# Nine-layer block on one core: projections, residual updates and layer norms of the neighbouring attention calls placed inside the running one

## The chip, the cores and the metric

One core of one Trainium2 chip runs the whole program in one launch. The metric is the device time of that launch in microseconds (us); the kernel before is timed in three runs. One further execution was recorded by the profiler, and all rows below are from it. The engines are TensorE (PE; PEld is its weight load), VectorE (DVE), ScalarE (ACT), GpSimd (POOL) and SyncE (SP), which here only issues DMAs.

## The reference, cut to what matters

The input x holds two batches (b0, b1) of 1024 tokens with 256 channels. It goes through a chain of layers; the five attention layers all have the same frame: layer norm (partly modulated by a condition vector), projection, attention with 16 heads of 16 channels, output projection, and an addition to x, partly with a gate.

```python
x = _L0(x, ctx, cond)      # cross attention over 77 context tokens
x = _L1(x, cond, ctx)      # self attention (1024 keys), cross attention, GELU MLP
x = _L2(x, cond, ctx)      # windows of 128 tokens (rolled by 64), top-16 cross attention, SwiGLU
x = _L3(x, cond, bank)     # three experts with a router
# one attention layer, per batch:
h = _ln(x) * (1 + scale) + shift
q, k, v = split(h @ w_qkv + b_qkv)        # cross: k, v from ctx
o = softmax(q @ k.T / 4) @ v              # 16 heads
x = x + gate * (o @ w_o + b_o)
```

## The kernel before, in words

The program is a chain of calls, named by layer and batch: x0 (cross), s1 (self), x1 (cross), the MLP m1, w2 (windows), t2 (top-16 cross), the MLP m2, and moe. Each has a call for b0 and one for b1. `schedule` writes the order of the stages once, and each engine walks that same list with its own part of every stage. The two batches don't depend on each other, so the projections of b1 stand ahead of the output projection of b0.

Between two attention calls n and n+1 the list has these stages. **turn**: 16 transposes on TensorE (L612) bring the normalized tokens `xn` into channel order, ScalarE evacuates them twice (L989), VectorE makes the low half of the f16 pair (L1291). **proj**: q and k (four pieces of 12 matmuls for self and windows, two for cross, L518), ScalarE writes the high half (L955), VectorE the low half (L1250), SP stores both to `scratch` in DRAM and loads them back in the row layout of the scores (L1794, L391); v (two pieces) goes to `vs` by VectorE. **post**: the output projection (two pieces), VectorE adds the result to x (L1424, or L1433 and L1435 where there is a gate). **norm**: statistics of the call n+2 on VectorE (L1272, L1277), the reciprocal deviation on GpSimd (L1662), and the scaling to `xn`: for the eight norms of the list `relaxed` on GpSimd (L1668), and VectorE then takes the statistics at the start of the next call (`norms_ahead`); otherwise on VectorE (L1284). After each norm GpSimd adds the output bias into x (L1685). GpSimd also clears two rows of `qs` ahead of every call (L1696, L1697).

An attention call has a first pass (L653, or L661 for 77 keys) whose row maxima VectorE takes (L1324, L1326); they are transposed (L673) and come back as a row of `qs` by DMA. Then there is a loop of steps: scores (L707), Exp on ScalarE (L1041), values (L734), and for each pair of heads VectorE normalizes the output (L1386 to L1395) and SP packs it into `ht`. The loop has 128 steps for self and 16 for the others. The first pass runs ahead by a fixed lead and then stands between the steps. In t2 VectorE finds the top 16 scores of each row instead of a maximum.

First pass, turned maxima and scores share three PSUM slots of two banks, in turn:

```python
elif k == "third":
    k = (0, 1, 3)[turn_of[0]]
    turn_of[0] = (turn_of[0] + 1) % 3
```

Work between calls takes four slots in turn instead. TensorE executes in program order; a matmul into a slot waits until ScalarE or VectorE has read that slot's last content.

Of the kernel before, what the change touches and what calls it, by code (L numbers as in the profile page):

```python
# [78 lines left out]
def schedule(stop):  # L79

    calls = []
    for name in ("x0", "s1", "x1", "m1", "w2", "t2", "m2", "moe"):
        calls += [(name, b) for b in range(B)]
        if name == stop:
            break
    ln = {name: d["ln"] for name, d in (*ATT.items(), *MLP.items())}
    ln["moe"] = 7  # L90
    out = [("prep",)]

    def norm(n, stage):
        if n < len(calls):
            out.append((stage, ln[calls[n][0]], calls[n][1]))

    def proj(n):
        if n < len(calls) and calls[n][0] in ATT:
            name, b = calls[n]
            if b == 0 and ATT[name]["kind"] in ("cross", "top"):  # L100
                out.append(("ckv", name))
            out.append(("proj", name, b))

    def body(n):
        name, b = calls[n]
        if name == "moe":


            parts = [(b_, r) for b_ in range(B) for r in range(2)] if b == 0 else []
            for i, (b_, r) in enumerate(parts):  # L110
                out.extend(("hidden3", b_, r, j) for j in range(4 if i else 0, 7))
                if r == 0:
                    out.append(("probs3", b_))
                out.append(("experts3", b_, r))
                for stage, js in (("routed3", (0, 1)), ("gated3", (2, 3))):
                    if i + 1 < len(parts):
                        out.extend(("hidden3", *parts[i + 1], j) for j in js)
                    out.append((stage, b_, r))
            return
        if name in ATT:  # L120
            out.append(("attn", name, b))
        else:
            out.append(("up", name, b))
            norm(n + 1, "turn")
            out.append(("down", name, b))

    norm(0, "norm")
    out.append(("mods", 0))
    norm(0, "turn")
    proj(0)  # L130
    if len(calls) > B:
        out.append(("mods", 1))
    norm(1, "norm")
    body(0)
    norm(1, "turn")
    for n in range(len(calls)):
        nxt = calls[n + 1] if n + 1 < len(calls) else None
        proj(n + 1)
        if calls[n][0] in ATT:
            out.append(("post", *calls[n]))  # L140
        if calls[n] == ("x0", B - 1) and len(calls) > B:
            out.append(("mods", 2))
        norm(n + 2, "norm")
        if nxt == ("moe", 0):
            out.append(("prep3", "keys"))
        first = nxt and nxt[0] == "moe"
        if first:
            norm(n + 2, "turn")
        if nxt == ("moe", 0):
            out.extend([("scores3", b) for b in range(B)] + [("prep3", "values")]  # L150
                       + [("evidence", b) for b in range(B)] + [("router", b) for b in range(B)])
        if nxt:
            body(n + 1)
        if nxt and not first and nxt[0] not in MLP:
            norm(n + 2, "turn")
    return out
# [1808 lines left out]
```

## Time and profile before

| what | value |
|---|---|
| time, median of three runs | 1858.94 us (1858.2 to 1859.6) |
| profiled execution: time, span | 1860.17 us, 1858.4 us |
| mean granted TensorE clock | 0.802 of full speed |
| TensorE, VectorE, ScalarE, GpSimd busy | 72%, 67%, 37%, 28% of the span |
| DMA | 81.71 MB, mean 44 GB/s |

The busy shares are means over stretches with different limits. The rows below are therefore taken by stretch: a call reaches from its first first-pass matmul on TensorE to its last value matmul, and a gap from there to the next call's first matmul. A granted clock of 1.0 stands for 2.4 GHz, one of 0.5 for 1.2 GHz; a value between is a mean over both.

### The profile page before, as it was taken

Reading aid. Unit: us, or ns where it says so; the run is one execution under the profiler, and the core shown is the slowest. Engines: PE = TensorE matmul, PEld = TensorE weight load, DVE = VectorE, ACT = ScalarE, POOL = GpSimd, SP = SyncE. Lnnn points to the kernel's source line nnn. Section 1 sums busy time; section 2 is a strip of 40 time slices with the busy share of each in tenths; the row PEclk is TensorE's granted clock in tenths of the full one; section 3 lists DMA queues with packets and bytes.
Section 4 is the critical chain, followed back from the end, with each engine's and each line's share of the span. In section 5 each row is a group of like instructions: output and inputs, shape, how many; then the busy total and the mean of one; then the engine's idle time right before and its main releaser. Section 6 shows DMA issues by size and latency. Waiting matters only on the chain. (4 is left out here: it accounts for less than half of the span.)

```text
span 1858.4 us, 25370 instructions
## 1 busy us (share of the span) xinstructions
PE 1341.5 (72%) x9073; PEld 699.1 (38%) x9073; DVE 1253.6 (67%) x3124; ACT 679.0 (37%) x820; POOL 526.3 (28%) x388
## 2 busy tenths in 40 slices
PE   2676867777677786778876664545447998999996
PEld 2432611112311113325554443323324556655565
DVE  8567388884788856675537466996997875434443
ACT  0243125666156673244423241331332211334431
POOL 6344025001030003332306452763762700000000
PEclk9765769999789997658996766556557999799998
DMA  5422601000500003311043613003003200000000
GB/s 174 117 59 53 138 10 55 7 7 9 114 4 7 7 7 84 83 34 31 1 91 80 137 31 74 1 9 71 1 10 111 80 1 12 1 1 12 12 13 12
DMA packets 57854, 81.71 MB, mean 44 GB/s; under 512 B 18557, under 2 KB 29058, under 8 KB 57474
## 3 DMA queue, kind: packets, MB, share of 16 engines
q1 hardware_dynamic: 43906, 55.09, 11.6%
q10 hardware_dynamic: 10272, 13.47, 4.1%
q0 software_dynamic: 3552, 11.54, 2.1%
q8 instruction: 73, 1.20, 0.3%
q14 instruction: 51, 0.42, 0.1%
HBM read 52.05 MB, written 17.25 MB: 37 GB/s over the span
## 5 line engine op out<-in xcount | busy, mean ns | idle before, releaser
L1041 ACT ACTIVATE area<-psum 128x1024 f32<-128x1024 f32 (+1 forms) x352 | 346.0, 1028 | 371.8 <-PE psum L707 312.9
L1324 DVE TENSOR_REDUCE mhalves<-psum 128x2 f16<-128x1024 f32 x256 | 307.0, 1224 | 37.9 <-PE psum L653 32.2
L734 PE MATMUL psum<-area,vs 128*32 128x512 f32 (+1 forms) x1408 | 232.2, 740 | 9.9 <-ACT area L1041 5.3
L707 PE MATMUL psum<-qs,ks 49*128 49x512 f16 (+1 forms) x640 | 139.4, 447 | 67.2 <-DVE mhalves L1324 25.5
L1660 POOL TENSOR_SCALAR vare<-mv 128x8 f32<-128x8 f32 x16 | 4.0, 248 | 588.5 <-DVE mv L1277 524.9
L653 PE MATMUL psum<-ks,qs 49*128 49x512 f16 x512 | 108.4, 423 | 74.1 <-ACT area L1041 49.6
L518 PE MATMUL psum<-ht,wm 128*128 128x512 f16 x576 | 133.4, 394 | 14.3 <-ACT area L1065 8.4
L695 PE MATMUL psum<-identf,vs 128*77 128x128 f32 x256 | 63.7, 428 | 99.1 <-POOL vs L1724 99.1
L707 PEld LDWEIGHTS psum<-qs,ks 49*128 49x128 f16 (+1 forms) x640 | 32.0, 104 | 260.6 <-issue 117.2
L1696 POOL MEMSET qs<- 1x4096 uint32 x10 | 35.0, 3504 | 329.0 <-PE psum L707 312.2
L1326 DVE TENSOR_REDUCE m<-psum 128x8 f16<-128x616 f32 (+1 forms) x96 | 88.2, 934 | 47.7 <-PE psum L661 46.9
L518 PE MATMUL psum<-wm,area 128*128 128x256 f16 (+1 forms) x904 | 112.8, 286 | 6.2 <-DVE area L1564 2.4
L661 PE MATMUL psum<-ks,qs 49*128 49x77 f16 (+1 forms) x1024 | 57.6, 262 | 69.3 <-ACT area L1036 22.3
L1250 DVE SCALAR_TENSOR_TENSOR area<-psum,cols,area 128x1024 f16<-128x1024 f32 (+1 forms) x34 | 37.9, 1123 | 102.7 <-ACT area L955 102.7
L518 PE MATMUL psum<-ht,wa 128*128 128x512 f16 x336 | 86.7, 423 | 27.7 <-issue 27.7
L518 PEld LDWEIGHTS psum<-wm,area 128*128 128x128 f16 (+1 forms) x904 | 95.5, 106 | 20.4 <-DVE area L1564 2.7
L518 PE MATMUL psum<-wa,ht 128*128 128x256 f32 (+1 forms) x512 | 95.3, 346 | 9.1 <-issue 5.4
L695 PEld LDWEIGHTS psum<-identf,vs 128*77 128x77 f32 x256 | 51.6, 246 | 124.4 <-POOL vs L1724 124.4
L518 PE MATMUL psum<-ks,area 128*128 128x256 f16 x672 | 82.7, 281 | 11.7 <-issue 6.7
L518 PEld LDWEIGHTS psum<-ht,wm 128*128 128x128 f16 x576 | 57.5, 101 | 88.9 <-issue 17.7
L518 PEld LDWEIGHTS psum<-wa,ht 128*128 128x128 f32 (+1 forms) x512 | 81.0, 160 | 22.7 <-issue 10.1
L1542 DVE TENSOR_TENSOR area<-onorm,area 128x512 f16<-128x512 f32 x56 | 38.8, 693 | 74.2 <-ACT area L1111 74.2
(207 smaller groups left out, 2428.9 us busy)
## 6 DMA issues: line engine op xcount, KB each, us to landing
scratch<-area SPq DMA_DIRECT2D x28, 512.0 KB, 5.3
ht<-onorm SPq DMA_DIRECT2D x288, 32.0 KB, 2.0
...
```

The costliest lines, as they stand in the source:

```text
L518: mm = pe.matmul(dst, lhs, rhs, start=(i == 0), stop=(i == len(pairs) - 1))
L653: mm = pe.matmul(sl[k][:, j * 512:(j + 1) * 512], qs[lo:lo + HALF, p, t * P:(t + 1) * P], ks[lo:lo + HALF, 2 * p + j, n * 512:(n + 1) * 51 ...
L661: mm = pe.matmul(sl[k][:, j * 512 + t4 * nk:j * 512 + (t4 + 1) * nk], qs[lo:lo + HALF, p, t * P:(t + 1) * P], ks[lo:lo + HALF, 2 * p + j, ...
L695: mm = pe.transpose(sl[k][0:S, lo:lo + P], src[:, j, t4, :], identf[:, :])
L707: mm = pe.matmul(sl[k][0:nk, j * 512:(j + 1) * 512], ks[lo:lo + HALF, 2 * p + j, at_:at_ + nk], qs[lo:lo + HALF, p, qh * 512:(qh + 1) * 51 ...
L734: mm = pe.matmul(o[32 * c:32 * c + 32, :], vs[0:nk, vt, 2 * p + j, :], e[qh][0:nk, j, :], start=(kt == 0), stop=(kind != "self" or kt == T ...
L1041: act.activation(pr[0:nk, n % RP, :], src[0:nk, :], ACT.Exp, scale=SCALE).then_inc(free(("s", a, b, i)), 1)
L1250: dve.scalar_tensor_tensor(out=st[:, j % 2, 1, 0:n], in0=src[:, 0:n], scalar=cols[:, col:col + 1], in1=st[:, j % 2, 0, 0:n], op0=ALU.add, ...
L1324: dve.tensor_reduce(mhalves[:, p % 2, n, :, t:t + 1], src, AX.X, ALU.max, negate=True).then_inc(free(("p1", a, b, p, u)), 1)
L1326: dve.tensor_reduce(m16[:, p % MP, :, 4 * u:4 * u + 4], src[:, :, 0:4 * nk].rearrange("p j (q s) -> p j q s", q=4), AX.X, ALU.max, negate= ...
L1542: dve.tensor_tensor(hid3[:, 1, ch, :], hid32[:, ch % 2, :], hid3[:, 0, ch, :], ALU.subtract).then_inc(sem("low"), mark("low", "moe", b, r, ...
L1696: pool.memset(v[ROWM:ROWM + 1, :], 0)
```

## The change

The stages are cut into pieces (one per slot), and a plan `BESIDE` puts pieces of the neighbouring calls at numbered steps of the running attention call: the post of the call before, norm and scale of the call after, its turn, its projections, and the loads of its first half of heads (`in`). All of them take slots of the ring of three. The steps of the plan are the same on all engines. Only the turns and projections of x0 b0 and w2 b0, and the posts of x1 b1 and t2 b1, stay outside.

VectorE scales the tokens for six of the eight norms of `relaxed`; only the two of s1 stay on GpSimd. To make room, the layout of k is halved, v has two buffers with 17 columns for each head, and scratch areas move. The rows that GpSimd cleared are brought by DMA from a row of zeros in DRAM (`zrow`). All loads of q and k are now on SP's queue; before, those of the second eight heads (m = 1) were on ScalarE's. The modulations `mods1` move from ahead of x0 b0 into it, and `mods2` from ahead of s1 b0 into it (from step 80).

```diff
+    cross = dict(post=2, norm=4, turn=(8, 1), proj=(10, 1), load=14)
+    self_ = dict(post=2, norm=5, turn=(20, 2), proj=(26, 4), load=72)
+    top = dict(post=1, norm=3, turn=(6, 1), proj=(8, 1), load=12)
+
+    def chain(t, a, b, norm, before=None):
+        runs = []
+        if before:
+            runs.append((t["post"], 1, post_pieces(*before)))
+        runs.append((t["norm"], 1, [("norm", *norm), ("scale", *norm)]))
+        runs.append((*t["turn"], turn_pieces(*norm)))
+        if a:
+            runs += [(*t["proj"], proj_pieces(a, b)), (t["load"], 1, [("in", a, b, 0)])]
+        return runs
+
+    early = dict(norm=1, turn=(5, 1), proj=(7, 1), load=13)
+    BESIDE.clear()
+    BESIDE.update({
+        ("x0", 0): spread(*chain(early, "x0", 1, (0, 1)), (10, 2, [("mods", 1), ("weights", "ada2")])),
+        ("x0", 1): spread(*chain(dict(cross, load=15), "s1", 0, (1, 0), ("x0", 0))),
+        ("s1", 0): spread(*chain(self_, "s1", 1, (1, 1), ("x0", 1)), (10, 1, [("weights", "x0")]), (80, 8, [("mods", 2), ("weights", "m1")])),
+        ("s1", 1): spread(*chain(self_, "x1", 0, (2, 0), ("s1", 0))),
+        ("x1", 0): spread(*chain(cross, "x1", 1, (2, 1), ("s1", 1)), (9, 1, [("weights", "s1")])),
+        ("x1", 1): spread(*chain(cross, None, None, (3, 0), ("x1", 0))),
+        ("w2", 0): spread(*chain(early, "w2", 1, (4, 1))),
+        ("w2", 1): spread(*chain(dict(cross, load=15), "t2", 0, (5, 0), ("w2", 0))),
+        ("t2", 0): spread(*chain(top, "t2", 1, (5, 1), ("w2", 1))),
+        ("t2", 1): spread(*chain(top, None, None, (6, 0), ("t2", 0))),
+    })
...
+def post_pieces(a, b):
+    return [("post", a, b, g) for g in range(2)]
...
+def spread(*runs):
+
+    out = {}
+    for first, apart, pieces in runs:
+        for n, s in enumerate(pieces):
+            out.setdefault(first + apart * n, []).append(s)
+    return out
...
-        relaxed = [s for s, following in zip(sched, sched[1:]) if s[0] == "norm" and following[0] == "attn" and following[1] != "t2"]
+        relaxed = [s for s in inside if s[0] == "norm" and s[1] == 1]
...
+        def ring_of(*s):
+
+            return "third" if s in inside else None
...
                     if qh and i > 1:
                         values(i - 3)
+                    for s in BESIDE[a, b].get(i, ()):
+                        run[s[0]](*s[1:])
                 values(len(steps) - 2)
...
-                if norms_ahead:
-                    ln(*norms_ahead.pop())
...
-                if m == 0:
-                    stack_in(sp, t, a, b, m, n)
...
+            def bring(a, b, m):
+
+                if ATT[a]["kind"] in ("self", "win"):
+                    stack_in(sp, "k", a, b, m, L)
+                elif b == 0:
+                    stack_in(sp, "k", a, "c", m, B * S)
+                stack_in(sp, "q", a, b, m, L)
...
+                if per == 2:
+                    pack(HP - 2)
+                following = [s for s in inside if s[0] == "in" and call_before(*s[1:3]) == (a, b)]
+                for s in following:
+                    bring(*s[1:3], 1)
+                pack(HP - 1)
```

TensorE in x1 b0, steps 1 to 4, before (L707 scores, L661 first pass, L673 turned maxima, L734 values):

```order
L707 MATMUL psum<-qs,ks 77x512 x2
L661 MATMUL psum<-ks,qs 128x77 x8
L673 MATMUL psum<-identh,m 16x128
L707 MATMUL psum<-qs,ks 77x512 x2
L661 MATMUL psum<-ks,qs 128x77 x8
L707 MATMUL psum<-qs,ks 77x512 x2
L661 MATMUL psum<-ks,qs 128x77 x8
L673 MATMUL psum<-identh,m 16x128
```

The same place in the changed kernel (L747 scores, L701 first pass, L713 turned maxima, L776 values; L556 is the accumulation of every projection, here the post of s1 b1):

```order
L747 MATMUL psum<-qs,kreg 77x512 x2
L701 MATMUL psum<-kreg,qs 128x77 x8
L713 MATMUL psum<-identh,m 16x128
L556 MATMUL psum<-wa,ht 128x256 x8
L747 MATMUL psum<-qs,kreg 77x512 x2
L701 MATMUL psum<-kreg,qs 128x77 x8
L776 MATMUL psum<-area,vreg 32x512 x4
L556 MATMUL psum<-wa,ht 128x256 x8
L747 MATMUL psum<-qs,kreg 77x512 x2
```

The two pieces of the post stand between the scores of neighbouring steps; before, both stood in the gap behind s1 b1. The turn pieces and projections of x1 b1 stand likewise between steps 8 and 12.

VectorE in x1 b0, steps 3 to 7 of the changed kernel (L1359 row maxima, L1373 turned maxima, L1419 to L1428 normalizing, L1305 and L1310 statistics, L1320 scaling):

```order
L1359 TENSOR_REDUCE m<-psum 128x2x4
L1373 COPY mt<-psum 16x128
L1424 STREAM_TRANSPOSE area<-psum 128x512
L1427 RECIPROCAL rec<-area 128x16
L1428 TENSOR_TENSOR area<-area,rec 128x16x16
L1305 BN_STATS stats<-x 128x6 x8
L1310 BN_AGGR mv<-stats 128x2 x8
L1359 TENSOR_REDUCE m<-psum 128x2x4
L1419 STREAM_TRANSPOSE onorm<-area 128x512
L1320 TENSOR_SCALAR xn<-x,mv,cols 128x256 x8
L1359 TENSOR_REDUCE m<-psum 128x2x4
```

The statistics moved from the start of the call to its fifth step, and the eight instructions of the scaling are new on this engine.

SP ahead of w2 b0, before (L1794 stores to DRAM, L391 loads of the first eight heads, L1817 rows of maxima):

```order
L1794 DMA scratch<-area 128x2x1024
L391 DMA qs<-scratch 16x4x1024 x6
L1794 DMA scratch<-area 128x2x1024
L391 DMA ks<-scratch 16x4x1024 x6
L1794 DMA scratch<-area 128x2x1024 x2
L1817 DMA qs<-mt 1x8x128 x10
```

The same place in the changed kernel (L1822 stores, L425 loads, L429 rows of zeros, L1849 rows of maxima):

```order
L1822 DMA scratch<-kreg 128x2x1024 x4
L425 DMA kreg<-scratch 16x4x1024 x6
L425 DMA qs<-scratch 16x4x1024 x6
L429 DMA qs<-zrow 1x4096 x2
L425 DMA kreg<-scratch 16x4x1024 x6
L425 DMA qs<-scratch 16x4x1024 x6
L429 DMA qs<-zrow 1x4096 x2
L1849 DMA qs<-mt 1x8x128 x10
```

All loads stand behind the fourth store now, and those of the second eight heads are in the same queue.

## Rows read from the trace of the kernel before

Each line of a window holds its start and end, its length, the busy time of PE, PEld, DVE, ACT and POOL, the granted clock, the DMA share and GB/s. A line of a timeline holds start, duration, engine, line, operation, number, and the idle time before it with what ended it.

**Rows 1.** Windows over four calls: x1 b0, s1 b0, t2 b0, w2 b0.

```profile
718.96:760.31 41.35, 30.72 (x232) 9.04 (x232) 32.89 (x67) 15.89 (x16) 27.45 (x24) 0.50 0.29 72
...
236.34:449.39 213.05, 151.15 (x1034) 30.76 (x1032) 175.11 (x189) 125.19 (x128) 41.59 (x40) 0.92 0.06 17
...
1142.32:1262.07 119.75, 53.22 (x320) 31.91 (x320) 112.44 (x818) 35.93 (x48) 83.78 (x54) 0.50 0.07 15
...
971.57:1021.51 49.94, 30.31 (x520) 21.66 (x520) 37.60 (x65) 17.23 (x17) 31.66 (x31) 0.60 0.41 93
```

**Rows 2.** Windows over the eight gaps between attention calls, columns as above.

```profile
118.72:144.02 25.30, 17.20 (x76) 11.35 (x72) 10.42 (x14) 6.72 (x6) 3.69 (x2) 0.83 0.33 82
...
186.31:236.34 50.03, 43.28 (x220) 32.26 (x216) 18.07 (x32) 9.06 (x8) 3.70 (x2) 0.77 0.61 135
...
449.39:482.32 32.93, 27.59 (x148) 17.55 (x144) 13.71 (x14) 8.95 (x8) 4.26 (x2) 0.90 0.45 98
696.14:718.96 22.82, 17.39 (x92) 12.23 (x88) 13.10 (x15) 6.55 (x8) 4.26 (x2) 0.98 0.43 98
...
760.31:786.47 26.16, 17.45 (x76) 11.97 (x72) 10.61 (x14) 6.00 (x6) 3.90 (x2) 0.83 0.36 81
...
1021.51:1062.25 40.74, 28.00 (x151) 18.80 (x144) 17.38 (x19) 9.92 (x12) 22.43 (x20) 0.83 0.56 136
1111.14:1142.32 31.18, 21.54 (x99) 14.43 (x88) 16.18 (x22) 7.50 (x8) 4.45 (x2) 0.82 0.37 86
...
1262.07:1287.18 25.11, 17.29 (x76) 11.41 (x72) 12.88 (x15) 6.72 (x6) 1.74 (x1) 0.82 0.35 79
```

**Rows 3.** Groups by line and form, TensorE: the first pass of self.

```profile
L653 PE MATMUL psum<-ks,qs 49*128 49x512 f16 x512 | 108.4, 423 | 74.1 <-ACT area L1041 49.6 <-DVE mhalves L1324 22.0 <-DVE onorm L1433 1.4
```

**Rows 4.** Timeline of VectorE: last transposes of x0 b1, s1 b0, w2 b0.

```profile
190.74 0.71 DVE L1386 STREAM_TRANSPOSE onorm<-area 128x512 f32<-128x512 f32 x1 [0.35 <-DMA ht<-onorm]
...
451.19 0.71 DVE L1386 STREAM_TRANSPOSE onorm<-area 128x512 f32<-128x512 f32 x1
...
1029.04 0.71 DVE L1386 STREAM_TRANSPOSE onorm<-area 128x512 f32<-128x512 f32 x1 [0.93 <-DMA ht<-onorm]
```

**Rows 5.** Timeline of VectorE at t2 b0's start: statistics and scaling.

```profile
1141.70 2.71 DVE L1272 BATCH_NORM_STATS2 stats<-x 128x6 f32<-128x256 f32 x8
...
1147.37 2.67 DVE L1284 TENSOR_SCALAR xn<-x,mv,rstd 128x256 f32<-128x256 f32 x8 [2.28 <-POOL rstd L1662]
```

**Rows 6.** Timeline of TensorE in three gaps: turn, projections, posts, modulation.

```profile
449.56 1.97 PE L612 MATMUL psum<-identf,xn 128*128 128x128 f32 x16
456.60 13.14 PE L518 MATMUL psum<-ht,wa 128*128 128x512 f16 x48 [5.07 <-issue]
469.57 12.47 PE L518 MATMUL psum<-wa,ht 128*128 128x256 f16 x80
...
776.22 7.07 PE L518 MATMUL psum<-wa,ht 128*128 128x256 f32 x32
...
219.99 1.17 PE L518 MATMUL psum<-silc,wm 128*128 128x2 f32 x10
```

**Rows 7.** Groups by line and form, VectorE: low halves, gated addition.

```profile
L1250 DVE SCALAR_TENSOR_TENSOR area<-psum,cols,area 128x1024 f16<-128x1024 f32 x28 | 36.0, 1284 | 102.7 <-ACT area L955 102.7
...
L1435 DVE TENSOR_TENSOR x<-onorm,x 128x1024 f32<-128x1024 f32 x20 | 24.5, 1225 | 0.7
```

**Rows 8.** GpSimd's scaling by form; timelines of VectorE and GpSimd at 16.9 us.

```profile
L1668 POOL TENSOR_SCALAR xn<-x,mv,rstd 128x256 f32<-128x256 f32 x64 | 78.5, 1227 | 6.4
...
16.89 7.09 DVE L1173 TENSOR_SCALAR area<-area,mv,rstd 77x256 f32<-77x256 f32 x1 [1.57 <-POOL rstd L1616]
...
16.92 6.92 POOL L1622 MEMSET ks<- 1x8192 f16 x1
```

**Rows 9.** Timeline of SP's queue ahead of w2 b0.

```profile
964.55 2.65 SPq L391 DMA_DIRECT2D ks<-scratch  x6
967.24 0.94 SPq L1794 DMA_DIRECT2D scratch<-area  x2
```

More of the change, by code:

```diff
@@ L76 @@
 LN_MOD = {0: ("ssq", 0, 2), 1: ("mod1", 2, 0), 3: ("mod1", 8, 6), 4: ("ada2", 2, 0), 5: ("ada2", 8, 6), 6: ("ada2", 14, 12)}
[L79 to L155, printed above, removed]
@@ new lines, in proj_pieces, with turn_pieces @@
+def proj_pieces(a, b):
+    both = ATT[a]["kind"] in ("self", "win")
+    keys = [] if both or b else [("ckv", a, m) for m in range(CC)] + [("ckvv", a)]
+    return keys + [("proj", t, a, b, m) for t, m in split_order(a)] + ([("projv", a, b, g) for g in range(2)] if both else [])
+def turn_pieces(i, b):
+    return [("turn", i, b, c) for c in range(CC)]
+def post_pieces(a, b):
[6 more added lines that the diff above has]
+    return out
@@ L156, in schedule, with in_order @@
+def in_order(sched):
+    out = []
+    for s in sched:
+        out.append(s)
+        if s[0] == "attn":
+            plan = BESIDE[s[1:]]
+            out += [piece for step in sorted(plan) for piece in plan[step]]
     return out
@@ L202, in build @@
     seen, count, ring, turn_of = {}, {}, [0], [0]
-    sched = schedule(stop)
-    stages = [s[0] for s in sched]
+    plan_beside()
+    sched = schedule()
+    flat = in_order(sched)
+    inside = [s for plan in BESIDE.values() for pieces in plan.values() for s in pieces]
     with ExitStack() as ctx:
@@ L922, in gated3, with nothing @@
                     mm.then_inc(sem(f"full{k}"), 1)
-            run = {"prep": prep, "mods": mod_stage, "ckv": ckv, "norm": lambda i, b: None, "turn": ln, "proj": proj, "attn": attn, "post": post,
+            def nothing(*_):
+                pass
+            run = {"prep": prep, "mods": mod_stage, "ckv": ckv, "ckvv": ckvv, "norm": nothing, "scale": nothing, "turn": ln, "proj": proj,
+                   "projv": projv, "in": nothing, "weights": nothing, "attn": attn, "post": post,
                    "up": lambda m, b: mlp(m, b, False),
@@ L1407, in attn @@
                         normalize(p - 1, i % per - 2)
+                    for s in BESIDE[a, b].get(i, ()):
+                        run[s[0]](*s[1:])
                 for q in (HP - 2, HP - 1) if per == 2 else (HP - 1,):
@@ L1435, in update, with post @@
                     dve.tensor_tensor(xs, tmp, xs, ALU.add).then_inc(sem("xu"), mark("xu", s, b, r))
-            def post(a, b):
-                for g in range(2):
-                    update(a, b, g, ATT[a]["gate"])
+            def post(a, b, g):
+                update(a, b, g, ATT[a]["gate"])
             def mlp(m, b, lowering):
@@ L1585, in gated3, with nothing @@
                 dve.wait_ge(sem("xu"), at("xu", "moe", b, 2 * r + 1))
-            run = {"prep": prep, "mods": mod_stage, "ckv": ckv, "norm": ln, "turn": turn, "proj": proj, "attn": attn,
+            def nothing(*_):
+                pass
+            run = {"prep": prep, "mods": mod_stage, "ckv": ckv, "ckvv": ckvv, "norm": ln, "scale": scale, "turn": turn, "proj": proj,
+                   "projv": projv, "in": nothing, "weights": nothing, "attn": attn,
                    "post": post, "up": lambda m, b: mlp(m, b, False),
@@ L1922, in _ @@
                 run[s[0]](*s[1:])
-            if "probs3" not in stages:
-                last = next(s for s in reversed(sched) if s[0] in ("attn", "down"))
-                for b in range(B):
-                    for r in range(2):
-                        sp.wait_ge(sem("xu"), at("xu", last[1], b, r))
-                sp.dma_start(out_v, x[:]).then_inc(sem("stored"), mark("stored", "all", by=16))
             sp.wait_ge(sem("stored"), at("stored", "all"))
```

447 lines of the change are left out of this document (225 added, 222 removed).

## The prediction

> **What bounds the kernel now.** I read the windows first, then the groups by line, then the timelines of single engines. The windows show two kinds of limits. Inside a call the loop of steps sets the pace: in x1 b0 VectorE is busy 32.89 of 41.35 us and TensorE 30.72 at a granted clock of 0.50, in s1 b0 VectorE 175.11 of 213.05 and TensorE 151.15 at 0.92, in t2 b0 VectorE 112.44 of 119.75 [rows 1]. In the self call no engine is full: the first pass waits 49.6 us for ScalarE's Exp and 22.0 us for VectorE's reduces [rows 3], each time for a slot of the ring. Between calls nothing overlaps with a loop: the eight gaps sum to 25.30 + 50.03 + 32.93 + 22.82 + 26.16 + 40.74 + 31.18 + 25.11 = 254.3 us, and in them VectorE works only 112 us [rows 2]. The change empties the gaps and fills the calls. So the question is what a piece costs inside a call.
>
> **What the gaps give.** Of 254.3 us I take out mods2, from 219.99 [rows 6] to the start of s1 b0 at 236.34 [rows 1], 16.4 us: it moves into s1 b0 as one block on TensorE and costs about the same there. 237.9 us are left. VectorE's last normalization still has to end before the next reduces: 190.74 + 0.71 - 186.31 = 5.1 us after a cross call, 2.5 after self, 8.2 after windows [rows 2, 4]; t2 is put with self, whose instructions it shares. That is 3 x 5.1 + 2 x 2.5 + 2 x 8.2 + 2.5 = 39.2 us, which stay. In t2 the statistics and the scaling stand ahead of the first search, from 1141.70 to 1150.04 [rows 5], while the products begin at 1142.32 [rows 1]: 7 us of it go, twice 14. In s1 the statistics, 1147.37 - 2.28 - 1141.70 = 3.4 us [rows 5], leave the start of two calls, where reduces queue behind them: 6.8. In cross calls they lie in the wait for the rows of maxima; I count 0 (at most 3.4 each, 20 for six).
>
> **What the new queue costs.** Before w2 b0 the four loads and stores are interleaved; the last load of k is issued at 967.2 and the first matmul comes at 971.6, 4.4 us later [rows 1, 9]. Now 12 loads and 2 rows of zeros stand behind the last store, issued until 968.2. At 2.65 / 6 = 0.44 us each that makes 968.2 + 6.2 + 4.4 = 978.8, 7.2 us later. For s1 b0 the loads are called at the last step of x0 b1: 12 x 0.44 + 4.4 = 9.7 us, of which VectorE's tail hides 5.1, so 4.6 are lost. At x0 b0 the same queueing costs some 4 us, and about as much comes back because VectorE no longer clears q and k and no clearing by GpSimd holds it: 0, plus or minus 4. The second halves' loads also stand ahead of the last pack on SP. The next post waits for that pack, and behind the post on TensorE wait the scores; but the post stands at step 2, and 14 x 0.44 = 6.2 us of issues have passed by then, so I count 0.
>
> Together 237.9 - 39.2 + 14 + 6.8 - 7.2 - 4.6 = 207.7 us are to be had. Against that stands the price of the pieces.
>
> **The price of the pieces.** By VectorE's time: a norm 3.4 and a scaling 2.7 [rows 5], a turn piece 1.23 (a subtraction of the size of the addition), a projection piece 1.28, a v piece 1.23, a post piece 2.45 with gate and 1.23 without [rows 7]. By TensorE's time at full clock: two turn pieces 1.97, the two post pieces 7.07, so 3.5 each, a v piece (12.47 - 7.07) / 2 = 2.7 [rows 6]; a projection piece moves as many columns as a v piece, so 2.7 too (its row, 13.14 / 4 = 3.3, holds the rise of the clock). At half clock all are taken twice as long.
>
> For x0 b0, x0 b1, x1 b0, x1 b1, w2 b0, w2 b1 that gives VectorE 11.2, 16.0, 16.1, 11.1, 16.2, 16.1 us and TensorE at full clock 7.4, 25.2, 14.4, 9.0, 18.2, 15.4 (x0 b1: two posts, two turn pieces, four projections, two v pieces = 7.0 + 2.0 + 10.8 + 5.4; the others likewise). For s1 b0 and s1 b1 it is 16.0 and 16.1 on VectorE, 25.2 and 15.4 on TensorE, for t2 b0 and t2 b1 16.1 and 13.5 on VectorE, with TensorE idle for half of the call.
>
> VectorE's sum is 148.4. That is the bound from below: all of TensorE's work hides. The larger of both engines at full clock gives 11.2 + 25.2 + 16.1 + 11.1 + 18.2 + 16.1 = 97.9 for the six cross and window calls, 25.2 + 16.1 for s1, 29.6 for t2: 168.8 us. The self calls run at 0.92 [rows 1], so their part holds. In the six others the clock is the question. x1 b0 has 0.50 throughout [rows 1], while the gaps with dense projections have 0.77 to 0.98 [rows 2]. At half clock the six calls' TensorE work is twice 89.6 = 179.2 us. Against it stand at least 41.35 - 30.72 = 10 us of idle TensorE in each, 60 in all: 119 if all of it is filled, and the sum is 190. If none is filled it is 250, the bound from above. I take the middle of 168.8 and 190, 179.4: posts and turns stand between small matmuls and find the half clock, but four to six dense projection pieces in a row are what raised the clock in the gaps.
>
> The Trainium skill ("TensorE: Matmul & The Clock Gate", Part 1) says that the gate is set by how busy TensorE has lately been. By that, fuller calls would run at the higher level and the sum would be 168.8; x1 b0, with TensorE busy three quarters of its time at 0.50, speaks against it.
>
> **VectorE instead of GpSimd for six scalings.** Each costs VectorE 2.7 us (in the sums above) instead of 8 x 1.227 = 9.8 us on GpSimd [rows 8], which was hidden in a call. The earlier turn needs it: at 9.8 us plus the bias addition, GpSimd's chain would reach step 8 late. The gain is no term of its own.
>
> **The sum.** 207.7 - 179.4 = 28.3 us less than the profiled 1860.2, so 1831.9; the median of the runs shown is 1.2 below the profiled one, which makes 1831 us.
>
> **Rivals.**
> *TensorE's half clock stays, and the ring leaves its idle time unfilled* (slower). Place: the six cross and window calls. A post piece then takes 7 us at step 2, and behind it wait the scores, Exp and the values. It decides at 179.2 - 136.8 = 42 us: if less than that of the 60 us of idle time is filled, the change loses (136.8 is 207.7 less s1's and t2's 70.9). With half filled it is 1860.2 + 149 + 70.9 - 207.7 = 1872, with nothing filled 1903. For it: 0.50 in all cross calls at three quarters busy, and the waits for slots in [rows 3], which pieces with two readers in turn lengthen. Against it: nothing else of TensorE's lies on VectorE's path. The Trainium skill ("TensorE: Matmul & The Clock Gate", A second HAM failure mode: psum-queue depth-cycling) describes such short waits for slots as a cause of the falling clock.
> *The pieces lift the clock of the whole calls.* The price is 168.8, and the loops' own work shortens: in x1 b0 VectorE's 32.89 us and the wait at the start remain, I estimate 4 us for each of six calls. 1860.2 - 38.9 - 24 = 1797. For it: the gaps at 0.77 to 0.98 [rows 2]. Against it: x1 b0 at 0.50 [rows 1].
> *Only VectorE's time counts.* TensorE's and ScalarE's work hides in the waits: 1860.2 - (207.7 - 148.4) = 1801, and 1789 if most of mods2 hides too. For it: s1 b0, where TensorE idles for 62 us. Against it: program order on TensorE, where a piece of 2.7 us fits in no single wait.
> *GpSimd holds VectorE's scaling.* One scaling by VectorE took 7.09 us while GpSimd's memset took 6.92 [rows 8], eight of such size 2.67 when nothing ran there [rows 5]. Were each of six held for one bias addition of 4.5 us, the gain would shrink to 1 us: 1859, no change. Against it: the bias addition follows the scaling in its dependences. The Trainium skill ("GPSIMD Engine Reference", Specifications) says that both engines share an SBUF interface; the row agrees.
>
> **Chances.** The forecast (1815 to 1855) 0.44, half clock unfilled 0.24, higher clock 0.14, VectorE's time alone 0.12, GpSimd 0.06. The range from 1793 to 1874 leaves out most of VectorE's best case and the worse half of the half clock. A measurement of this kernel tells 0.2%, 3.7 us, from no change: faster 0.68, same 0.07, slower 0.25.
>
> **What would show it.** Right: gaps of 3 to 10 us between last values and next first pass; x0 b1 some 25 to 30 us longer, x1 b0 16 to 20, t2 b0 16; s1 b0 some 40 with mods2; w2 b0 beginning 7 us later than its projections did; the clock in cross calls above 0.6 from step 10 on. Wrong: cross calls 30 us longer at 0.50 (half clock), calls hardly longer than VectorE's added time, scalings of 5 us and more, or a first matmul that waits for q over 10 us at s1 b0.

## The result and the profile after

The changed kernel takes 1958.81 us (median of four runs, 1952.94 to 1964.51) against 1858.57 us: 1.054 of the time before, with a 95% interval of 1.051 to 1.057. It is 100 us slower; forecast were 1831 us, and the range ended at 1874.

The windows over calls of the changed kernel (columns as in [rows 1]): x0 b0, s1 b0, s1 b1, x1 b0, w2 b0, t2 b0.

```profile
72.02:139.13 67.11, 47.69 (x320) 23.79 (x320) 40.05 (x85) 22.25 (x22) 16.31 (x15) 0.66 0.21 52
...
245.16:508.14 262.98, 203.66 (x1248) 62.41 (x1248) 185.88 (x211) 134.97 (x136) 39.01 (x39) 0.87 0.17 39
508.07:754.58 246.51, 181.17 (x1124) 44.59 (x1120) 186.74 (x211) 132.62 (x136) 6.45 (x3) 0.87 0.09 19
754.52:825.18 70.66, 45.46 (x308) 20.92 (x304) 45.26 (x85) 21.65 (x22) 15.83 (x15) 0.68 0.23 57
...
1046.31:1125.77 79.46, 52.01 (x632) 32.69 (x632) 51.27 (x81) 26.82 (x29) 37.86 (x40) 0.68 0.37 91
...
1236.60:1368.69 132.09, 63.48 (x392) 40.48 (x392) 123.04 (x827) 42.41 (x54) 78.86 (x52) 0.64 0.12 26
```

Against [rows 1], x1 b0 grew from 41.4 to 70.7 us, s1 b0 from 213.1 to 263.0, w2 b0 from 49.9 to 79.5, t2 b0 from 119.8 to 132.1. Over all ten calls the growth is 282.5 us. In x1 b0 TensorE's busy time grew by 14.7 us and VectorE's by 12.4; their sum, 27.1, is nearly the whole growth of 29.3. That TensorE's growth equals the full-clock price of the prediction (14.4) is a coincidence: the granted clock rose from 0.50 to 0.68, the pieces took 20.9 us (L556 16.9, the transposes of L652 3.9), and the call's own matmuls took some 6 us less than before.

The windows over the gaps that are left (the other two are closed):

```profile
139.13:151.05 11.92, 0.25 (x4) 0.00 (x0) 2.87 (x7) 0.00 (x0) 0.00 (x0) 0.59 0.96 270
231.90:245.16 13.26, 0.24 (x4) 0.00 (x0) 4.58 (x9) 0.00 (x0) 0.00 (x0) 0.68 0.96 152
825.18:832.75 7.57, 0.24 (x4) 0.00 (x0) 3.18 (x7) 0.00 (x0) 0.00 (x0) 0.50 0.77 133
1125.77:1140.82 15.05, 0.24 (x11) 0.00 (x0) 2.67 (x6) 0.00 (x0) 0.00 (x0) 0.56 0.87 125
1222.17:1236.60 14.43, 0.24 (x11) 0.00 (x0) 4.12 (x9) 0.00 (x0) 0.00 (x0) 0.66 0.55 118
1368.69:1371.44 2.75, 0.25 (x4) 0.00 (x0) 0.07 (x1) 0.00 (x0) 0.00 (x0) 0.50 0.75 95
```

The gaps fell from 254.3 us [rows 2] to 65. In them VectorE works 17.5 us and TensorE 1.5, and the DMA engines are busy for 55 to 96% of the time. 282.5 - 189.3 + 4.5 (the stage of the MLP) = 97.7 us is the loss of the profiled executions, within 0.2 us.

How a piece stands in a call is best seen at the two post pieces of x1 b0. TensorE's timeline:

```profile
767.80 0.44 PE L701 MATMUL psum<-kreg,qs 49*128 49x77 f16 x8 [0.58 <-ACT area L1075]
...
768.71 5.65 PE L556 MATMUL psum<-wa,ht 128*128 128x256 f32 x16 [0.27 <-ACT area L1075]
774.29 0.41 PE L747 MATMUL psum<-qs,kreg 49*77 49x512 f16 x2
774.54 0.30 PE L701 MATMUL psum<-kreg,qs 49*128 49x77 f16 x8
774.77 1.07 PE L776 MATMUL psum<-area,vreg 77*32 77x512 f32 x8
775.77 3.72 PE L556 MATMUL psum<-wa,ht 128*128 128x256 f32 x16
779.42 0.41 PE L747 MATMUL psum<-qs,kreg 49*77 49x512 f16 x2
...
782.78 0.35 PE L701 MATMUL psum<-kreg,qs 49*128 49x77 f16 x8 [1.32 <-DVE m L1359]
```

VectorE in the same microseconds:

```profile
768.28 0.80 DVE L1359 TENSOR_REDUCE m<-psum 128x8 f16<-128x616 f32 x1 [0.65 <-PE psum L701]
769.00 0.20 DVE L1373 COPY mt<-psum 16x128 f16<-16x128 f16 x1
774.40 1.22 DVE L1465 TENSOR_TENSOR kreg<-psum,gates 128x1024 f32<-128x1024 f32 x1 [5.20 <-PE psum L556]
775.66 1.23 DVE L1467 TENSOR_TENSOR x<-kreg,x 128x1024 f32<-128x1024 f32 x1
776.80 0.79 DVE L1359 TENSOR_REDUCE m<-psum 128x8 f16<-128x616 f32 x1
779.53 1.23 DVE L1465 TENSOR_TENSOR kreg<-psum,gates 128x1024 f32<-128x1024 f32 x1 [1.93 <-PE psum L556]
```

While TensorE computes the first piece, VectorE waits 5.20 us: it has no other products to reduce, since at most three slots hold products and the next first-pass product stands behind the piece in TensorE's order. When the piece is done, VectorE empties it for 2.5 us, and the reduce that the loop needs comes behind that (776.80, its product was ready at 774.8). After the second piece it is TensorE that waits 1.32 us for the reduce. From the first-pass product at 767.80 to the third one behind it at 782.78 it takes 15.0 us. Before, a pair of steps in x1 b0 took 4.5 us, so three some 6.8; TensorE's first pass there:

```profile
735.09 0.47 PE L661 MATMUL psum<-ks,qs 49*128 49x77 f16 x8
...
736.91 0.47 PE L661 MATMUL psum<-ks,qs 49*128 49x77 f16 x8
...
739.61 0.47 PE L661 MATMUL psum<-ks,qs 49*128 49x77 f16 x8
```

### The profile page after: what moved, and what is told of

It reads as the page before. It is cut to its first block and busy times, and to the rows that moved or that the text cites. A ratio compares the mean times of both kernels' runs of the same rounds, so it can differ in the third digit from the quotient of the medians.

```text
span 1956.2 us, 25301 instructions
## 1 busy us (share of the span) xinstructions
PE 1344.5 (69%) x9073; PEld 697.0 (36%) x9073; DVE 1248.4 (64%) x3167; ACT 679.0 (35%) x820; POOL 402.0 (21%) x320
## 5 line engine op out<-in xcount | busy, mean ns | idle before, releaser
L776 PE MATMUL psum<-area,vreg 128*32 128x512 f32 (+1 forms) x1408 | 218.6, 698 | 9.4 <-ACT area L1075 6.6
L747 PE MATMUL psum<-qs,kreg 49*128 49x512 f16 (+1 forms) x640 | 136.6, 436 | 77.0 <-DVE mhalves L1357 27.0
L693 PE MATMUL psum<-kreg,qs 49*128 49x512 f16 x512 | 112.4, 440 | 69.7 <-ACT area L1075 33.2
L556 PE MATMUL psum<-wa,ht 128*128 128x256 f32 (+1 forms) x512 | 121.2, 402 | 38.0 <-DVE kreg L1465 21.5
L556 PE MATMUL psum<-ht,wm 128*128 128x512 f16 x576 | 131.8, 391 | 14.2 <-ACT area L1101 8.2
L701 PE MATMUL psum<-kreg,qs 49*128 49x77 f16 (+1 forms) x1024 | 55.0, 254 | 111.6 <-DMA qs<-zrow 80.1
L1359 DVE TENSOR_REDUCE m<-psum 128x8 f16<-128x616 f32 (+1 forms) x96 | 87.7, 930 | 61.6 <-PE psum L701 61.2
L747 PEld LDWEIGHTS psum<-qs,kreg 49*128 49x128 f16 (+1 forms) x640 | 31.6, 101 | 261.7 <-issue 110.0
L556 PEld LDWEIGHTS psum<-wa,ht 128*128 128x128 f32 (+1 forms) x512 | 95.7, 192 | 67.6 <-issue 50.1
L556 PE MATMUL psum<-ht,wa 128*128 128x512 f16 x336 | 95.0, 444 | 18.4 <-DVE ht L1326 13.3
L556 PE MATMUL psum<-wm,area 128*128 128x256 f16 x864 | 100.6, 277 | 4.4 <-DVE area L1595 2.4
L735 PE MATMUL psum<-identf,vreg 128*77 128x128 f32 x256 | 49.8, 359 | 72.3 <-POOL vreg L1743 48.2
L652 PE MATMUL psum<-identf,xn 128*128 128x128 f32 x256 | 53.5, 369 | 56.3 <-DVE xn L1320 23.9
L556 PEld LDWEIGHTS psum<-wm,area 128*128 128x128 f16 x864 | 85.8, 100 | 16.6 <-DVE area L1595 2.7
L556 PE MATMUL psum<-kreg,area 128*128 128x256 f16 x672 | 81.7, 279 | 11.7 <-issue 6.7
L701 PEld LDWEIGHTS psum<-kreg,qs 49*128 49x128 f16 x1024 | 39.4, 123 | 139.9 <-DMA qs<-zrow 85.6
L556 PEld LDWEIGHTS psum<-ht,wm 128*128 128x128 f16 x576 | 57.2, 100 | 87.5 <-issue 11.1
```

The lines of the kernel that those rows point to most:

```text
L556: mm = pe.matmul(dst, lhs, rhs, start=(i == 0), stop=(i == len(pairs) - 1))
L652: mm = pe.transpose(sl[k][:, t * P:(t + 1) * P], xn[:, t, c * P:(c + 1) * P], identf[:, :])
L693: mm = pe.matmul(sl[k][:, j * 512:(j + 1) * 512], qs[lo:lo + HALF, p, t * P:(t + 1) * P], ks[lo:lo + HALF, p, n * 512:(n + 1) * 512], star ...
L701: mm = pe.matmul(sl[k][:, j * 512 + t4 * nk:j * 512 + (t4 + 1) * nk], qs[lo:lo + HALF, p, t * P:(t + 1) * P], ks[lo:lo + HALF, p, at_:at_ ...
L735: mm = pe.transpose(sl[k][0:S, lo:lo + P], src[:, j, t4, :], identf[:, :])
L747: mm = pe.matmul(sl[k][0:nk, j * 512:(j + 1) * 512], ks[lo:lo + HALF, p, at_:at_ + nk], qs[lo:lo + HALF, p, qh * 512:(qh + 1) * 512], star ...
```

## The experiments

Three theories were compared. SUM: in a call a piece costs TensorE's time plus that of the engine that empties its slot. MAXIMUM: the step of the prediction, the larger of both counts. QUEUE: the loss lies in the loads on SP. SCALING stands for VectorE's scaling as such. Ratios are to the time before.

**Fewer matmuls in the projections.**

```diff
-                    mm = accumulate3(sl[k][:, n * 512:(n + 1) * 512],
-                                     [(hl(w, c, slice(lo, lo + P)), hl(hts[:, b], c, slice(n * 512, (n + 1) * 512))) for c in range(CC)])
+                    mm = accumulate(sl[k][:, n * 512:(n + 1) * 512], [(w[:, 0, 0, lo:lo + P], hts[:, b, 0, 0, n * 512:(n + 1) * 512])])
...
-                    mm = accumulate3(sl[k][:, t * C:(t + 1) * C],
-                                     [(hl(hts[:, b], c, slice(lo, lo + P)), hl(w, c, slice(2 * C, 3 * C))) for c in range(CC)])
+                    mm = accumulate(sl[k][:, t * C:(t + 1) * C], [(hts[:, b, 0, 0, lo:lo + P], w[:, 0, 0, 2 * C:3 * C])])
```

> The changed kernel, but each projection and v piece has 2 or 4 short sums of one matmul instead of 6 (one sixth of the matmuls; the other products are left out, so q, k and v are wrong). 28 such pieces stand inside calls, each 2.7 us of TensorE at full clock, so 2.25 less. SUM (inside a call a piece costs TensorE's time plus the time of the engine that empties its slot): 28 x 2.25 = 63 us less, and some 10 more from the 8 pieces outside, about 1885. MAXIMUM (the two engines overlap, only the larger counts): only x0 b1, s1 b0 and w2 b0 have more TensorE than VectorE, 9 + 9 + 2 = 20 us less and 10 outside, about 1930. QUEUE (the loss is in the loads that stand behind the packs on SP): no change inside, about 1950.

1907.47 us, ratio 1.026 (1.024 to 1.028): 51 us less than the changed kernel, halfway between SUM's 73 and MAXIMUM's 30. The calls lost 47 us, where SUM has 63 and MAXIMUM 20. By call, w2 b0 lost 13.5 us (SUM 13.5, MAXIMUM 2), and x1 b0, s1 b1, w2 b1 and x0 b0 lost 4.8, 4.9, 4.3 and 3.6 (SUM 4.5, MAXIMUM 0); s1 b0 lost 9.8 (13.5 and 9). x0 b1 lost only 5.2 (13.5 and 9) and t2 b0 nothing (4.5 and 0). The two calls without such pieces, x1 b1 and t2 b1, moved by 0.3 and 0.4. Why x0 b1 kept most of its time isn't shown: its clock fell from 0.68 to 0.57, but x1 b0 and w2 b0, which fell to 0.60, lost the full amount.

**Less of VectorE's low halves.**

```diff
+                dve.memset(kreg[:, 4096:6144], 0.0)
...
-                dve.scalar_tensor_tensor(out=st[:, j % 2, 1, 0:n], in0=src[:, 0:n], scalar=cols[:, col:col + 1], in1=st[:, j % 2, 0, 0:n],
+                w = 64
+                dve.scalar_tensor_tensor(out=st[:, j % 2, 1, 0:w], in0=src[:, 0:w], scalar=cols[:, col:col + 1], in1=st[:, j % 2, 0, 0:w],
```

> The changed kernel, but VectorE writes 64 of 1024 columns of each low half of q and k (the rest is left at zero). 22 pieces in calls lose 1.28 - 0.15 = 1.13 us of VectorE each. SUM: 25 us less, and 3 more outside, about 1931. MAXIMUM: TensorE is the larger in the calls with most of the pieces, so at most 8 us less, about 1950. QUEUE: no change, 1958.

1937.09 us, ratio 1.042 (1.040 to 1.044): 21.7 us less, where SUM has 28 and MAXIMUM at most 8. MAXIMUM, by which VectorE's share was free in the calls with most of the pieces, falls. But the gain isn't spread as SUM has it: s1 b0, w2 b0 and x0 b0 lost 8.2, 7.1 and 3.4 us (4.5, 4.5 and 2.3 expected), t2 b0 2.0 and x1 b0 1.0 (2.3 each), and x0 b1, s1 b1 and w2 b1 nothing (4.5, 2.3 and 2.3). So over the whole kernel both shares of a piece count, TensorE's in most calls and VectorE's mainly in three.

**Scaling on GpSimd again.**

```diff
-        relaxed = [s for s in inside if s[0] == "norm" and s[1] == 1]
+        relaxed = [("norm", *k) for k in ((0, 1), (1, 0), (1, 1), (2, 0), (2, 1), (3, 0), (4, 1), (5, 0))]
```

> The changed kernel with the scaling of the six norms on GpSimd again. SUM: 6 x 2.7 = 16 us less, about 1942, if GpSimd's 9.8 us end before the turn; in x0 b0 and w2 b0, where the turn stands four steps behind the norm, TensorE waits some 5 us each, so 6 to 16 us less. SCALING (the loss comes from VectorE's scaling and what GpSimd does beside it): 40 us less and more.

1967.24 us, ratio 1.058 (1.055 to 1.060): not faster, 8 us slower. My expectation was wrong: GpSimd's 10 us ended too late for turns at step 8 (5 in the early ones), and TensorE, in order, waited there: the transposes waited 21.6 us for GpSimd's `xn` instead of 3.9. Given this plan, VectorE's scaling is the better choice.

**Loads on GpSimd's queue.**

```diff
-                for s in following:
-                    bring(*s[1:3], 1)
                 pack(HP - 1)
...
+                    if s[0] == "in":
+                        bring(*s[1:])
+                second_halves(a, b)
```

> The changed kernel with all loads of q and k on GpSimd's queue instead of SP's, at the same steps, so that they stand behind no pack and no pack behind them. SUM: the eight gaps (65 us in the changed kernel) shrink to the tails of VectorE, some 40, so 20 to 25 us less, about 1935; the calls stay as long. QUEUE: 60 us less and more, below 1900, since the first pass waits 93 us for the last of these loads.

1929.57 us, ratio 1.038 (1.034 to 1.042): 29 us less. Of the eight gaps four are closed, the others are 5.5 to 9.2 us; in x0 b1 and w2 b1 the wait only moved into the call (there the first score comes 21.8 and 21.1 us after the first product instead of 8.9 and 15.9). In the profiled execution (1936 us) the gaps fell by 37 us and the calls grew by 26. So the queue is worth 20 to 30 us and not the whole loss; QUEUE's 60 did not come. One reason stands in SP's timeline of the changed kernel at the end of x0 b0:

```profile
134.08 2.45 SPq L1865 DMA_DIRECT2D ht<-onorm  x4
136.58 0.58 SPq L1898 DMA_DIRECT2D wm<-in_L_xcond_w_ada_dram  x1
137.20 2.41 SPq L1865 DMA_DIRECT2D ht<-onorm  x4
139.73 2.91 SPq L425 DMA_DIRECT2D qs<-scratch  x6
142.69 0.59 SPq L429 DMA_DIRECT2D qs<-zrow  x2
143.32 7.65 SPq L1865 DMA_DIRECT2D ht<-onorm  x8
151.07 3.39 SPq L425 DMA_DIRECT2D qs<-scratch  x6
```

The loads are placed at step 13, but they stand behind packs that wait for VectorE, and are issued when the call has ended at 139.13. The next call's first product comes at 151.05. The order is not all: the load of `wm` issued at 136.58 moves 2304 KB and took 9.5 us to land, and the DMA engines are 96% busy in this gap. In the kernel with GpSimd's queue, q's loads that were issued beside the same load took up to 12.1 us to land (median 10.5), those issued some 20 us earlier 3.4 to 5.0. At the end of x0 b0 VectorE's normalization waits 7.7 us for packs, and 10.8 in the kernel with the other queue. Which part each transfer has in these waits, no run tells apart.

**All projection pieces on one step.**

```diff
-    cross = dict(post=2, norm=4, turn=(8, 1), proj=(10, 1), load=14)
-    self_ = dict(post=2, norm=5, turn=(20, 2), proj=(26, 4), load=72)
-    top = dict(post=1, norm=3, turn=(6, 1), proj=(8, 1), load=12)
+    cross = dict(post=2, norm=4, turn=(8, 1), proj=(10, 0), load=14)
+    self_ = dict(post=2, norm=5, turn=(20, 2), proj=(26, 0), load=72)
+    top = dict(post=1, norm=3, turn=(6, 1), proj=(8, 0), load=12)
...
-    early = dict(norm=1, turn=(5, 1), proj=(7, 1), load=13)
+    early = dict(norm=1, turn=(5, 1), proj=(7, 0), load=13)
```

> The changed kernel with all projection pieces of a call on one step (self 26, cross 10, windows and x0 b0 7, t2 8) instead of on steps 1 or 4 apart. SUM, because scores, first pass and pieces alternate in program order and each waits for the slot of the one before: adjacent pieces take the three slots in turn, so VectorE empties one while TensorE fills the next; of 28 pieces in eight calls 20 hide their 1.25 us, 25 us less, about 1933. If instead the three slots themselves make the pieces serial whatever their order: no change, 1958.

1954.68 us, ratio 1.052 (1.048 to 1.055): not told apart from the changed kernel. By call the two outcomes divide. In s1 b0 the six pieces delay the following scores by 17.4 us (from step 26 to step 27, against before) instead of 24.9 (from step 25 to 49); the call has 256.5 us instead of 263.0 (261.8 and 263.3 in the two runs above that leave its pieces and norm alone). In x1 b0 two pieces cost the same. TensorE and VectorE at that step of s1 b0 in this kernel:

```profile
331.05 11.64 PE L587 MATMUL psum<-ht,wa 128*128 128x512 f16 x48
342.53 5.40 PE L587 MATMUL psum<-wa,ht 128*128 128x256 f16 x48
347.87 0.39 PE L778 MATMUL psum<-qs,kreg 49*128 49x512 f16 x2
```

```profile
336.24 1.28 DVE L1313 SCALAR_TENSOR_TENSOR kreg<-psum,cols,kreg 128x1024 f16<-128x1024 f32 x1 [3.55 <-ACT kreg L1033]
338.83 1.28 DVE L1313 SCALAR_TENSOR_TENSOR kreg<-psum,cols,kreg 128x1024 f16<-128x1024 f32 x1 [1.31 <-ACT kreg L1033]
341.58 1.28 DVE L1313 SCALAR_TENSOR_TENSOR kreg<-psum,cols,kreg 128x1024 f16<-128x1024 f32 x1 [1.47 <-ACT kreg L1033]
```

TensorE runs through 17 us without a wait and VectorE empties a slot beside it. So in this row of six pieces the two engines overlap on the three slots: it is the alternation with scores and first pass that makes VectorE's share count. Spread pieces cost 4.15 us each (2.7 + 1.28 = 4.0 by SUM), adjacent ones 2.9.

**All pieces between the calls again.** `between` is called behind each attention call:

```diff
+def between(a, b):
...
+        if ("turn", *norm, 0) not in plan:
+            out += turn_pieces(*norm)
+        if not any(s[0] == "proj" for s in plan):
+            out += proj_pieces(na, nb) + [("in", na, nb, 0), ("in", na, nb, 1)]
...
+            out += post_pieces(a, b)
```

> The changed kernel with turns, projections, loads and posts between the calls again, in the order of before (loads of the second eight heads on ScalarE's queue, the first ones interleaved with the stores). Norm and scaling stay inside at their steps, mods1 and mods2 too. SUM: of the 283 us by which the calls grew there remain the norm and the scaling, VectorE's 6.1 us in five cross and window calls and 3.4 in x0 b1, and mods1's 8 in x0 b0; the gaps come back: about 1895. If the loss lay in layout, queue or zero rows and not in the pieces: above 1930.

1926.0 us, ratio 1.035 (1.033 to 1.037): only 33 us less, 31 above my expectation. So two thirds of the net loss are not in the turns, projections, loads and posts. Windows of this kernel: x0 b0, x1 b0, x1 b1.

```profile
69.39:125.51 56.12, 40.31 (x280) 20.42 (x280) 36.31 (x83) 17.17 (x17) 14.47 (x15) 0.56 0.23 50
731.01:782.60 51.59, 31.00 (x232) 8.95 (x232) 35.97 (x75) 15.89 (x16) 14.75 (x15) 0.50 0.26 57
807.22:863.44 56.22, 34.67 (x248) 12.14 (x248) 38.45 (x78) 20.36 (x20) 7.15 (x4) 0.50 0.16 30
```

Three things that had stayed inside show. x1 b0 is 10 us longer with a norm and a scaling alone. x1 b1 has the turn for m1 b0 as well (two pieces) and is 14 us longer. x0 b0 has mods1 between steps 10 and 11:

```profile
105.07 6.99 PE L590 MATMUL psum<-cols,wm 128*128 128x2 f32 x32
111.92 6.39 PE L590 MATMUL psum<-wm 128*128 128x256 f32 x16
```

**One part alone: VectorE's scaling in the kernel before.**

```diff
-                if ("norm", i, b) not in relaxed:
+                if ("norm", i, b) not in relaxed or i != 1:
```

> The kernel before with one part of the change alone: VectorE scales six of the eight norms, at the start of the call, right behind the statistics. SUM: six times up to 2.3 us of waiting for GpSimd's reciprocal and 2.7 of scaling ahead of the next reduces, less what the wait for the rows of maxima hides: 10 to 25 us more than before, 1870 to 1885. If the scaling is free: 1859.

1870.44 us against 1862.55 in the same runs, ratio 1.0048 (1.0033 to 1.0063): 8 to 9 us slower for six scalings, some 1.5 us each, so about half of the 2.7 us of each counts here. My expectation was that the wait for the rows of maxima hides the rest; that isn't shown.

**Pieces inside t2 b0 only.** Against the kernel with all pieces between the calls (`POST_OUT` and `PROJ_OUT` list what stands there):

```diff
-POST_OUT = (('x0', 0), ('x0', 1), ('s1', 0), ('s1', 1), ('x1', 0), ('w2', 0), ('w2', 1), ('t2', 0))
-PROJ_OUT = (('x0', 1), ('s1', 0), ('s1', 1), ('x1', 0), ('x1', 1), ('w2', 1), ('t2', 0), ('t2', 1))
+POST_OUT = (('x0', 0), ('x0', 1), ('s1', 0), ('s1', 1), ('x1', 0), ('w2', 0), ('t2', 0))
+PROJ_OUT = (('x0', 1), ('s1', 0), ('s1', 1), ('x1', 0), ('x1', 1), ('w2', 1), ('t2', 0))
```

> As the kernel with all pieces between the calls, but post of w2 b1, turn and projection of t2 b1 stay inside t2 b0, where VectorE is the bound and TensorE idles half of the time. SUM: the gap ahead of t2 b1 shrinks from some 25 us to a post with its waits, 12, and t2 b0 grows by VectorE's 10 us; w2 b1's gap loses the post's 7: 10 us less than the kernel with all pieces out.

1935.25 us, ratio 1.039 (1.037 to 1.041), 9 us slower instead of 10 faster. t2 b0 grew by 11.4 us, as expected, but the gap behind it stayed at 24.7 us: the post of t2 b0 waits 14.7 us for the last pack, and that now stands on SP behind the loads of the second eight heads. Those take 3.5 us to issue; what makes up the rest of the wait wasn't sought. The 9 us are not exact either: s1 b0, whose stages this edit leaves alone, has 228.3 us here and 222.4 in the kernel compared with.

```profile
1345.68 8.54 PE L590 MATMUL psum<-wa,ht 128*128 128x256 f32 x32 [14.71 <-DMA ht<-onorm]
```

**All pieces out, and GpSimd scales.** On the kernel with all pieces between the calls:

```diff
-        relaxed = [s for s in inside if s[0] == "norm" and s[1] == 1]
+        relaxed = [("norm", *k) for k in ((0, 1), (1, 0), (1, 1), (2, 0), (2, 1), (3, 0), (4, 1), (5, 0))]
```

> The kernel with all pieces between the calls, and GpSimd scales the eight norms again; the norm's statistics stay at step 4 (1 in x0 b0 and w2 b0, 5 in s1, 3 in t2). In the kernel with all pieces out, x0 b1, whose scaling is on GpSimd, was as long as before, while calls with VectorE's scaling were 6 to 14 us longer. SUM with waits (a scaling in the loop costs VectorE's 2.7 us, the wait for GpSimd's reciprocal ahead of it, and the slots that stay full meanwhile): some 6 us for each of six calls less, 1890. If only the 2.7 us count: 1910.

1909.88 us, ratio 1.027 (1.024 to 1.029): 16 us less, in sum the 2.7 us for each of six and no more. x1 b0:

```profile
726.15:771.20 45.05, 30.80 (x232) 9.01 (x232) 31.87 (x64) 15.87 (x16) 17.77 (x14) 0.50 0.27 56
```

6.5 us of the 10 are gone there and 5.9 in w2 b1, but x1 b1 gained nothing (57.2 us): its turn at step 8 waits five times, 0.5 to 0.9 us each, for GpSimd's scalings.

**All pieces out, norm and scaling by VectorE at the start of the call.** On the kernel with all pieces between the calls:

```diff
-        runs.append((t["norm"], 1, [("norm", *norm), ("scale", *norm)]))
+        runs.append((-1, 0, [("norm", *norm), ("scale", *norm)]))
...
                 side(start)
+                for s in BESIDE[a, b].get(-1, ()):
+                    run[s[0]](*s[1:])
```

> The kernel with all pieces between the calls, norm and scaling by VectorE at the start of the call, behind the reduces of the lead, where the wait for the rows of maxima lies. SUM: the place in the loop is what costs, so the calls lose most of their growth: 1885. If VectorE's scaling costs wherever it stands: no change, 1926.

1899.42 us, ratio 1.021 (1.018 to 1.024): 27 us less, 14 above my expectation. Moving the norm to the start gained more than moving the scaling to GpSimd.

**Everything put back in the changed layout.** The edits of the last two together, and:

```diff
-        ("x0", 0): spread(*chain(early, "x0", 1, (0, 1)), (10, 2, [("mods", 1), ("weights", "ada2")])),
+        ("x0", 0): spread(*chain(early, "x0", 1, (0, 1))),
...
-           ("in", "x0", 0, 0), ("in", "x0", 0, 1)]
+           ("in", "x0", 0, 0), ("in", "x0", 0, 1), ("mods", 1), ("weights", "ada2")]
...
+    if (a, b) == ("x1", 1):
+        out += turn_pieces(3, 0)
```

> The changed kernel's layout, buffers, rows of zeros by DMA and SP loads order of before, with everything that moved put back: pieces between the calls, statistics at the start of the call, scaling on GpSimd, mods1 ahead of x0 b0 (mods2 stays inside s1 b0). If the places of the pieces, of the norm and of mods1 make up the whole loss: within 8 us of the time before, 1855 to 1867. If layout or zero rows cost something of their own: above 1870.

1871.09 us, ratio 1.007 (1.004 to 1.009): 12 us above before, 4 above the band that I gave. So the places make up nearly the whole loss. In its windows x1 b1 is as long as before (42.1 and 42.3 us), x0 b0 3.4 us shorter and x1 b0 2.9 longer:

```profile
69.62:111.92 42.30, 29.72 (x232) 8.49 (x232) 30.55 (x67) 17.16 (x17) 24.41 (x23) 0.55 0.40 112
709.56:753.79 44.23, 30.79 (x232) 9.00 (x232) 31.51 (x67) 15.87 (x16) 24.78 (x23) 0.50 0.29 67
779.35:821.44 42.09, 30.38 (x232) 8.71 (x232) 33.16 (x67) 15.87 (x16) 17.00 (x12) 0.51 0.20 38
```

What is left over lies in the two t2 calls (126.1 and 128.6 us against 119.8 and 120.2; their norm stands inside the call here, two pieces of turn in the second) and in w2 b0 (54.9 against 49.9, whose cause was not sought). Since not everything of t2 was put back, the 12 us aren't shown to be a cost of the layout. No kernel of these was faster than the one before.

## Why the prediction was wrong

**The step that failed is the price of the pieces.** It took the larger of VectorE's and TensorE's time for each call and filled TensorE's idle time at half clock with pieces: 179.4 us, with mods2's 16.4 and less the 20.8 of the leads 175. Measured is a growth of 282.5 us. At pieces that stand one by one between the steps, VectorE and TensorE hardly overlap: each hands its products on through three slots in program order, and while one is at a piece the other soon has nothing to do. With the prediction's own prices as a sum, 148.4 of VectorE and 89.6 + 40.6 of TensorE (t2's is hidden) and mods2's 16.4, less 20.8, it would have been 274 us, and 287 with the 13 of mods1 (below). By group that is 176 us for the six cross and window calls (189 with mods1; measured 175), 82.3 for s1 with mods2, less the lead (82.6), and 15.6 for t2, less the lead (24.6). The agreement is partly luck, since single terms are off: in the six calls TensorE's pieces took 129 us, between the 89.6 of full and the 179.2 of half clock, while the loops' own matmuls got shorter, and the norm cost more than its price (below). A low clock alone doesn't explain the loss: with these 129 us TensorE is the larger in all six calls, and the larger of the two, with 11 for mods1, gives 140 us, 35 too few. The experiments with less TensorE work (51 us gained of 73) and less VectorE work (21.7 of 28) show both shares as costs; that the engines wait in turn is read in the timelines of x1 b0.

**mods1 was missed.** It was told of, and priced in no term. Before, it lay beside the loads of q:

```profile
62.04 3.63 PE L518 MATMUL psum<-silc,wm 128*128 128x2 f32 x32
65.53 5.39 PE L518 MATMUL psum<-wm,area 128*128 128x256 f32 x16
...
65.88 2.67 SPq L391 DMA_DIRECT2D qs<-scratch  x6
```

Inside x0 b0 it is 13.4 us at half clock, and the call is 10 to 13 us shorter without it: 42.3 us in the last kernel, against 55.4 with GpSimd's scaling and the norm in the loop and 52.2 with VectorE's scaling and the norm at the start.

**The gaps.** 39.2 + 4.6 us were to stay, 65 did, and the wait ahead of s1 b0 was 13.3 us, over the 10 that the prediction named as a sign of being wrong. A loss like the loads' term for s1 b0 (4.6 us) comes behind x0 b0, x1 b0, w2 b0 and w2 b1 too, since the loads stand behind packs and the projections end late in a short call. The 39.2 us took VectorE's tails to stay as they were. But VectorE's last normalizations now wait for packs that land beside the loads, 7.7 us after x0 b0, 12.2 after w2 b0 and 4.8 after x1 b0, and the tail of x0 b0 is 13.8 us instead of 5.1. With loads on another queue, which gained 29 us in the median, such waits stayed. VectorE in the changed kernel behind x0 b0 and w2 b0:

```profile
147.82 0.71 DVE L1419 STREAM_TRANSPOSE onorm<-area 128x512 f32<-128x512 f32 x1 [7.74 <-DMA ht<-onorm]
...
1142.33 0.71 DVE L1419 STREAM_TRANSPOSE onorm<-area 128x512 f32<-128x512 f32 x1 [12.23 <-DMA ht<-onorm]
```

**The norm in the loop.** In cross calls its statistics were priced as VectorE's 3.4 us and the scaling as 2.7, and in x0 b1 and w2 b0, where TensorE was the larger, VectorE's time counted for nothing; a norm and a scaling alone made x1 b0 10 us longer. Moving both from step 4 to the start gained 27 us, moving the scaling to GpSimd 16. Not priced at all is that GpSimd's addition, which follows a scaling, holds VectorE's normalization: 3 to 4 us instead of 0.4 in x1 b0, x1 b1 and w2 b1. It did so before too (in x1 b0 and x1 b1), and over the whole trace such excess is no larger than before, so it explains no difference of the whole.

**What held.** w2 b0 starts later: the stage from x1 b1 to w2 b0 grew by 4.5 us (7.2 predicted). t2 grew by 12.3 us in both calls (9.1 and 6.5 predicted, VectorE's 16.1 and 13.5 less the 7 of the lead); the sizes were too low by 3 and 6 us. The clock in the cross and window calls rose to 0.58 to 0.68.

**The rivals.** The slower one had the right sign, and the right reason in part: the ring leaves TensorE's idle time unfilled. Its clock was wrong, 0.58 to 0.68 in the cross calls instead of 0.50, and the 1903 us of its worst case were exceeded, since it still let VectorE's time overlap. The one of a higher clock had the direction of the clock right, but the calls got no shorter by it. VectorE's time alone, 148.4 us, is refuted by the 282.5 and by the run with fewer matmuls. GpSimd holding the scaling didn't occur: eight scalings in x1 b0 took 2.7 us as before.

The loss in steps, each from a run: the layout, mods2 in its new place and what of t2 wasn't put back 12 us (1859 to 1871); mods1 and m1's turn inside calls and the norm's place in the loop 39 (to 1910); VectorE's scaling in the loop 16 (to 1926); turns, projections, loads and posts inside calls 33 (to 1959). Each step is uncertain by some 5 us, and the order counts: in the changed kernel itself, GpSimd's scaling was 8 us slower and not faster. The last step is small because the gaps gave back most of it: 207 us of growth against 179 of gaps.

Open is what the 12 us of the first step are made of, why less TensorE work gained so little in x0 b1 and less VectorE work nothing in three calls, and why adjacent pieces gain in self and not in cross calls; the clock there may cover it, which no run tested.
